# Score maxima of two attentions: three PSUM banks instead of two, the values' output in one bank instead of two

## The edit

pS gets three banks, pO one; pA keeps its four. An item now takes slot idx % 3 and waits for the reduce three items earlier. The transpose always takes slot 0, and so does the first item of the next unit, which follows it on TensorE; that item waits until VectorE has copied the transposed maxima out. The first product with the values of each query group waits until ScalarE has copied out the group just before it, where it waited for the one before that.

```diff
-        pS = a_.ps("pS", [P, 2, CH], F32)
+        pS = a_.ps("pS", [P, 3, CH], F32)
         pA = a_.ps("pA", [P, 2, 2, CH], F32)
-        pO = a_.ps("pO", [P, NC, CH], F32)
+        pO = a_.ps("pO", [P, CH], F32)
...
                 def store(r, u):
-                    sp.wait_ge(s_of, NC * (g + 2))
+                    sp.wait_ge(s_of, 1 + NC * (g + 1))
...
                 def row_item(r, u, idx):              # TensorE
                     use = USES * g + idx
-                    slot = (u * USES + idx) % 2
+                    slot = idx % 3
-                    pe.wait_ge(s_mx, use + 1)
+                    pe.wait_ge(s_mx, use + 2 if idx == 0 else use)
...
                 def turn_maxima(r, u):
                     pe.wait_ge(s_mm, g + 1)
-                    pe.wait_ge(s_mx, use + 1)
-                    nc.tensor.transpose(pS[0:2 * QT, (u * USES + NROW) % 2, 0:P], mm_[:, :], identf[:, :]).then_inc(s_s, 1)
+                    pe.wait_ge(s_mx, use)
+                    nc.tensor.transpose(pS[0:2 * QT, NROW % 3, 0:P], mm_[:, :], identf[:, :]).then_inc(s_s, 1)
...
                 def times_v(r, u, n):
                     if first:
                         pe.wait_ge(s_of, NC * g + c + 1)
-                        last = nc.tensor.matmul(pO[2 * HD * a:2 * HD * a + HD + 1, c, q0 - c * CH:q0 - c * CH + w],
+                        last = nc.tensor.matmul(pO[2 * HD * a:2 * HD * a + HD + 1, q0 - c * CH:q0 - c * CH + w],
...
-                    nc.scalar.activation(ot[0:2 * HD + HD + 1, u % 2, c, :], pO[0:2 * HD + HD + 1, c, :], ACT.Copy
+                    nc.scalar.activation(ot[0:2 * HD + HD + 1, u % 2, c, :], pO[0:2 * HD + HD + 1, :], ACT.Copy
...
-                    nc.vector.tensor_reduce(mx[:, half, a, i:i + 1], pS[:, (u * USES + idx) % 2, 0:w], AX.X, ALU.max
+                    nc.vector.tensor_reduce(mx[:, half, a, i:i + 1], pS[:, idx % 3, 0:w], AX.X, ALU.max
...
-                    nc.vector.tensor_scalar(mT[:, u % 2, :], pS[0:2 * QT, (u * USES + NROW) % 2, 0:P], -1.0 / MS, None,
+                    nc.vector.tensor_scalar(mT[:, u % 2, :], pS[0:2 * QT, NROW % 3, 0:P], -1.0 / MS, None,
...
-                nc.vector.memset(pO[:, :, :], 0.0).then_inc(s_of, 2)
-                dve.wait_ge(s_of, 2)
+                nc.vector.memset(pO[:, :], 0.0).then_inc(s_of, 1)
+                dve.wait_ge(s_of, 1)
```

## The program it belongs to

```python
# first attention
coef = einsum('bhqd,bhkd->bhqk', q_h, k_h) / scale
coef = where(causal, coef, -inf)
att = einsum('bhqk,bhkd->bhqd', softmax(coef, axis=-1), v_h)
# second attention: k and q change places
scores = einsum('bsnh,btnh->bnst', k, q) / sqrt(HEAD_SIZE)
scores = triu(scores) + -10000.0 * tril(ones, k=-1)
out = einsum('bnkq,bknh->bqnh', softmax(scores, axis=2), v)
x = x + layernorm(out @ Wo + bo)
```

## Baseline

| What | Value |
|---|---|
| Time, median of three runs | 3299.18 us (3297.33 to 3302.53) |
| Profiled execution | 3300.09 us, span 3298.4 us |
| Share of the span | PE 86%, DVE 62%, ACT 44%, POOL 28% |
| First attention, 400 to 600 us: busy | PE 172.69, DVE 165.43, ACT 129.29 of 200 us, PEclk 1.00 |
| Second attention, 1900 to 2200 us: busy | PE 290.31, DVE 196.79, ACT 158.21 of 300 us, PEclk 1.00 |
| Reduces of the maxima (L756) | 465 in 300 to 600 us, 492 in 1800 to 2200 us |

### Profiler output for the unedited kernel

One profiled execution on the slowest core, in us unless ns is written; L12 is line 12 of the kernel. 1 busy time (PEld: TensorE's weight loads), 2 busy tenths in 40 slices (PEclk: granted clock), 3 DMA queues, 4 the chain that ended last, 5 costly groups with the idle time before them and its releaser, 6 DMA issues. The chain is left out here.

```text
span 3298.4 us, 52329 instructions
## 1 busy us (share of the span) xinstructions
PE 2825.7 (86%) x16808; PEld 1302.6 (39%) x16808; DVE 2036.6 (62%) x4127; ACT 1444.9 (44%) x2102; POOL 936.8 (28%) x1108
## 2 busy tenths in 40 slices
PE   5668888867999999699979999999564999998798
PEld 2323333323444444244423333333233446665343
DVE  5668888854445554334256666665585676775885
ACT  3426666652222222143425555555366115764232
POOL 2421221222222333243411111111465003231762
PEclk7869999988999999899979999999787999999899
DMA  4222111121111110223242232221696206986632
GB/s 144 86 69 71 43 47 44 43 59 50 39 39 39 48 43 13 118 78 116 77 121 65 68 75 70 66 65 44 180 298 224 84 36 235 315 302 248 212 133 103
DMA packets 236778, 347.21 MB, mean 105 GB/s; under 512 B 97511, under 2 KB 131943, under 8 KB 228048
## 3 DMA queue, kind: packets, MB, share of 16 engines
q1 hardware_dynamic: 220256, 307.60, 30.2%
q0 software_dynamic: 15360, 30.26, 3.1%
q10 hardware_dynamic: 1008, 7.34, 0.6%
HBM read 242.78 MB, written 122.16 MB: 111 GB/s over the span
## 5 line engine op out<-in xcount | busy, mean ns | idle before, releaser
L756 DVE TENSOR_REDUCE b_mx<-b_pS 128x1 f32<-128x512 f32 (+3 forms) x1536 | 787.8, 552 | 271.0 <-PE b_pS L632 205.0
L714 ACT ACTIVATE b_pt<-b_pA 128x1024 bf16<-128x1024 f32 (+7 forms) x768 | 580.3, 808 | 521.1 <-PE b_pA L654 514.6
L632 PE MATMUL b_pS<-b_ks,b_qs 96*128 96x512 bf16 (+7 forms) x1536 | 488.4, 341 | 110.8 <-DVE b_mx L756 64.7
L611 POOL TENSOR_SCALAR_AFFINE_SELECT b_pt<-b_pt 128x256 bf16<-128x256 bf16 (+1 forms) x512 | 207.4, 417 | 961.3 <-ACT b_pt L714 961.2
L668 PE MATMUL b_pO<-b_pt,b_vt 128*33 128x512 f32 (+7 forms) x2304 | 384.7, 441 | 3.6 <-POOL b_pt L611 3.5
L654 PE MATMUL b_pA<-b_qs,b_ks 97*128 97x512 f16 (+7 forms) x1536 | 373.3, 329 | 2.0 <-ACT b_pt L714 2.0
L2152 PE MATMUL m_pG<-m_xT,we 128*128 128x512 f16 x1536 | 344.7, 381 | 9.3 <-DMA m_xT<-xnt 9.3
L1263 PE MATMUL d_pG<-d_xT,Wg 128*128 128x512 bf16 x1408 | 314.9, 383 | 20.3 <-DVE d_xT L1425 19.7
L632 PEld LDWEIGHTS b_pS<-b_ks,b_qs 96*128 96x128 bf16 (+1 forms) x1536 | 148.3, 97 | 458.0 <-DVE b_mx L756 339.5
L1275 PE MATMUL d_pY<-Wd,d_hT 128*128 128x512 f16 x1056 | 232.8, 379 | 5.0 <-POOL d_hT L1356 5.0
L636 PE MATMUL b_pS<-identb,mask_qk 128*128 128x128 bf16 x1024 | 229.9, 225 | 0.0
(11 more groups left out here) (281 smaller groups left out, 3888.3 us busy)
## 6 DMA issues: line engine op xcount, KB each, us to landing
qk<-a_qk SPq DMA_DIRECT2D x24, 1024.0 KB
b_qs<-qk SPq DMA_DIRECT2D x128, 128.0 KB, 2.7
b_ks<-qk SPq DMA_DIRECT2D x128, 128.0 KB, 3.1
ot<-b_ot SPq DMA_DIRECT2D x128, 128.0 KB
m_ws<-in_L_ffn_Wg SPq DMA_DIRECT2D x64, 256.0 KB, 4.2
m_ws<-in_L_ffn_Wu SPq DMA_DIRECT2D x64, 256.0 KB, 4.7
m_ws<-in_L_ffn_Wd SPq DMA_DIRECT2D x64, 256.0 KB, 5.7
yb<-m_ye SPq DMA_DIRECT2D x64, 256.0 KB, 3.4
```

Of the source, the lines that this page charges most:

```text
L611: nc.gpsimd.affine_select(out=diag, in_=diag, compare_op=ALU.is_ge, fill=0.0, base=0, pattern=[[0, 2], [1, P]], channel_multiplier=-1).the ...
L632: last = nc.tensor.matmul(pS[:, slot, 0:w], qs[u][0:KR, a, i * P:(i + 1) * P], ks[u][0:KR, a, half * CH:half * CH + w], start=True, stop=n ...
L714: nc.scalar.activation(pt[:, n % RINGP, :, 0:w], pA[:, n % 2, :, 0:w], ACT.Exp, scale=scale).then_inc(s_exp, 1)
L756: nc.vector.tensor_reduce(mx[:, half, a, i:i + 1], pS[:, (u * USES + idx) % 2, 0:w], AX.X, ALU.max).then_inc(s_mx, 1)
```

## Measured

Change in run time: -1.8%.

| What | Before | After |
|---|---|---|
| Time, median of four runs each | 3300.86 us (3297.33 to 3303.70) | 3239.80 us (3234.09 to 3243.95) |
| Ratio | | 0.9815, 95% interval 0.9803 to 0.9828 |
| Profiled execution, span | 3298.4 us | 3239.5 us |

The kernel became 61 us faster, 1.85%. The time lies inside the forecast range of 3236 to 3287 us, near its fast end; the gain was about half as large again as the 42 us forecast.

A forecast was written before the change was run, and what follows sets the result against it. First attention: TensorE and VectorE nearly level, waiting for each other; second: TensorE sets the pace. Return of 1.2 us less 0.55 us at the transpose, 0.65 us in each of 64 units, 42 us: 3259 us, range 3236 to 3287.

The forecast's parts named there:

- The cost at the transpose: Next unit's first item must wait for the copy of the transposed maxima: TensorE stands about 0.55 us more in every unit.
- The single output bank: Values' output pO: should cost nothing, as its copy out ends at 1914.18 and the next product starts at 1915.21.
- The bank's return: Third score bank lets each item start one reduce (about 0.5 us) earlier, taking about 1.2 us off a unit in either attention.
- the 0.3 us under which the forecast saw the kernel become slower: Slower case, chance 0.09: VectorE's pace holds the items, the bank returns under 0.3 us a unit, transpose costs 0.55; 3315 us.
- idle time of VectorE that ends with an unmasked score matmul: First attention: VectorE waits 28.3 us for score tiles in 19.4 units, 1.5 us of a 15.5 us unit.
- 1.5 us of gaps: Second attention: TensorE's waits for a bank, counted through one unit, estimated at 1.5 us.
- a further wait of the item after it: Second attention, after the small key products: the item following the one at 1908.54 waits 0.23 us more.
- The heads: 36 items at the head of each attention: a few us may come from them.
- other losses: As much as the heads give may be lost where TensorE soon meets VectorE's own 0.55 us a reduce.

## Looking back

### Why the forecast was right on the way and low on the size

**The main cause.** The kernel went from 3300.9 to 3239.8 us because a third PSUM bank lets each score matmul start one reduce earlier. With the three banks in place but each matmul waiting for the reduce two items back, the kernel took 3340.3 us; with the wait three items back, 3239.8 us. The depth is worth some 100 us. The changed layout takes 30 to 40 us of that back, because the item behind the transpose of the maxima shares its bank: with each item waiting for the reduce two back, the new layout cost 38 us against the kernel before, and giving that item another bank in the changed kernel returned 30 us.

A steady unit, taken as the mean distance between transposes, shows the same without the ends of the attentions. The mean is (last start - first start) / (number - 1) of the transposes in 300 to 600 us and in 1800 to 2200 us:

| us a unit | First attention | Second attention |
|---|---|---|
| Before | 15.53 | 19.53 |
| Three banks, waits as with two | 16.05 | 20.12 |
| After | 14.34 | 19.11 |
| After, item behind the transpose in another bank | 13.81 | 18.51 |

**The cost at the transpose was forecast right.** The forecast charged 0.55 us a unit for the item that has to wait until the transposed maxima are copied out. Adding that wait without the depth cost 19.3 us over the 31.7 units of the first attention and 17.8 us over those of the second, 0.61 and 0.56 us a unit; by the distance of transposes 0.52 and 0.59 us. Removing it from the changed kernel, by giving that item the next bank, brought the time to 3209.4 us and returned 0.49 and 0.56 us a unit, 0.53 and 0.60 us by the transposes.

**The single output bank was forecast right.** It was to cost nothing, since the copy out ends about 1 us before the next product. With this part done alone the kernel took 1.0008 times the time before (0.9997 to 1.0019), and in the changed kernel the matmuls waited for such a copy 0.2 us in all.

**The bank's return was wrong in both attentions, in opposite directions.** The forecast gave the third bank 1.2 us a unit in each. Measured, by the wait alone, it is 54.2 / 31.7 = 1.71 us in the first and 30.3 / 31.7 = 0.96 us in the second (1.71 and 1.01 us by the transposes), so well above the 0.3 us under which the forecast saw the kernel become slower. Errors of +0.5 and -0.2 us a unit partly cancel; that the units' sum came near the forecast (47 us against 42 us) is luck in part.

In the first attention the forecast counted only the idle time of VectorE that ends with an unmasked score matmul. The busy time of each engine in 300 to 600 us shows the whole, for the kernel before, for three banks with the waits of two, and after (columns: PE, PEld, DVE, ACT and POOL busy, granted clock, DMA share, GB/s):

```profile
300.00:600.00 300.00, 258.90 (x1723) 112.71 (x1724) 248.24 (x508) 193.66 (x272) 61.56 (x157) 1.00 0.18 44
```

```profile
300.00:600.00 300.00, 252.26 (x1663) 108.77 (x1661) 240.12 (x491) 187.77 (x261) 58.63 (x148) 1.00 0.17 43
```

```profile
300.00:600.00 300.00, 268.97 (x1868) 122.19 (x1868) 260.39 (x550) 205.51 (x294) 66.25 (x168) 1.00 0.20 48
```

Of a unit of 15.53, 16.05 and 14.34 us VectorE is busy 12.85, 12.85 and 12.45 us (15.53 x 248.24 / 300 and so on) and idle 2.68, 3.20 and 1.89 us. So the copy at the transpose adds 0.52 us of idle time, and the depth takes away 1.31 us of idle time, close to the forecast, and 0.40 us of busy time besides: reduces that follow each other overlap in the trace. The forecast had no term for that 0.40 us.

In the second attention TensorE is the slower engine (in 1900 to 2200 us of the kernel before it was busy for 290 us, VectorE for 197 us). A step's four items come within two key products and are followed by the products with the values. The last of the four still waits for the first one's reduce: in the kernel after, the weight load at 1893.61 stood 0.34 us for it and the one at 1899.22 stood 0.45 us. The waits of the weight loads for a reduce fell from 104.5 to 35.2 us in 300 to 600 us, but in 1800 to 2200 us only as these lines show, first before, then after:

```profile
PEld b_pS L632 <- DVE b_mx L756: 96.5, 265, 0.8
```

```profile
PEld b_pS L632 <- DVE b_mx L756: 55.5, 125, 0.8
```

The forecast took 1.2 of an estimated 1.5 us of gaps as closed. It also misread a row of the kernel before: a score matmul starts at 1908.54, 0.5 us after the small key products at 1908.04, and the 0.23 us in the bracket of its row is idle time before it, within that 0.5 us, and not a further wait of the item after it. That the order of TensorE's work holds the rest is argued from these waits; no run changed that order.

**The heads were put down as a few us, and as cancelled by other losses.** They gave 8.5 and 6.9 us. There 36 items run with no other work beside most of them, and most pairs took 1.39 us with two banks. That is the trip through one bank: matmul, mask, reduce, and back. Three banks put three reduces of 0.476 us, 1.43 us, into a trip of 1.39 us, so VectorE is never without a tile. That is enough to fill it; by the same numbers a fourth bank would add nothing to such a run of reduces (an estimate, not tried). The 36th reduce ended 26.25 us after the first one began before, and 19.03 us after, in both attentions. TensorE's granted clock was 0.50, the lower level of 1.2 GHz, through all of these 36 in both kernels, so these 7.2 us are no gain of clock. In the first head the clock rose to 1.00 (2.4 GHz) behind them, at 230.1 us before and 222.4 us after, when TensorE had just been busy for 4.00 of 4 us (224 to 228) and 3.93 of 4 us (216 to 220); the remaining 1.3 us of that head may be clock.

**The sum again, with the measured terms.** Units of the first attention: (1.71 - 0.61) x 31.7 = 34.9 us; units of the second: (0.96 - 0.56) x 31.7 = 12.7 us; heads 15.4 us; together 63 us, against 61 us of time and 58.9 us of span. Of the 19 us by which the forecast fell short, the heads make the most. The 62.7 us are those of two single traces, and the stages outside the attentions lost 4 us of them.

**Banks in general.** The Trainium skill, page "Perfetto Trace Analysis", section "Optimizing Tensor Performance", Matmuls, says that independent matmul groups should rotate through different PSUM banks so that evacuation overlaps the next group's matmuls. The runs here agree and add a size: with two banks a matmul at 199.87 us already started before the reduces of 199.12 to 200.01 us had ended, and the third was worth 100 us of 3340 us. The same page, section "Matmul Optimizations", advises to use all eight banks. The kernel uses eight before and after (two, four and two; then three, four and one) and differs by 61 us, so here the question is which buffer a bank belongs to.

### What to carry to other kernels

Where nothing else holds the producer, as in the heads here, a ring of banks was deep enough once the depth times the consumer's time for one tile covered the trip through one bank (fill, hand over, drain, hand back): 2 x 0.476 us was short of 1.39 us, 3 x 0.476 us was not. Pairs of consumer work with a gap after each were the sign of one bank too few. Among other work the same bank was worth 1.7 us a unit in one attention and 1.0 us in the other, so measure it there. Take the bank from a buffer whose drain ends well before its next fill: here, with about 1 us of slack, the second output bank was worth nothing. When the ring is shared with another user, such as a transpose, do not give the item that follows it at once the same bank: moving the slots by one was worth another 30 us.

### What the runs showed of the hardware that was not expected

VectorE's reduces of score tiles out of PSUM overlap in the trace when the next tile is ready. The listed time of one does not change: a tile of 512 columns is listed with 0.69 us on average in 300 to 600 us, before and after, and the median over all widths is 0.59 us in both kernels. The 24 reduces of one unit, with listed times of about 13.2 us in sum, took 12.3 us of busy time as 12 pairs and 11.43 us in one piece. Each break in the stream thus costs about (12.3 - 11.43) / 11 = 0.08 us of busy time beside the idle time. The Trainium skill, page "Perfetto Trace Analysis", section "Optimizing Scalar/DVE Operations", says of the per-instruction data-access overhead that it is about twice as long in the profiled latency as in the engine's busy time, because the write-acknowledgement half overlaps with the next instruction. The trace agrees in that the listed times overlap by about 0.08 us; that the acknowledgement is what overlaps, no run here shows.
